# An early-fusion block on one core: larger tiled matmul groups, a narrower last chunk, and routing weights spread over partitions by DMA

## The chip, the cores and the metric

The kernel runs on one core of a Trainium2 chip. The metric is the device time of one launch in microseconds (us). The kernel before takes 1502.39 us, the median of three runs (1502.12 to 1505.99). Times inside the kernel come from one profiled execution, whose span from first to last instruction is 1502.5 us.

## The reference

Eight samples go through three blocks, each 64 features wide. First a token mixer on 1024 image tokens, without softmax; then 77 text tokens are appended (1101 tokens in all); then softmax attention; then a transformer layer with causal attention and a mixture of eight experts. Cut to what matters:

```python
# token mixer, T = 1024
q, k, v = x @ Wq + bq, x @ Wk + bk, x @ Wv + bv
y = einsum('bts,bsd->btd', gamma * (q @ k.T), v) @ Wo + bo
h = concat([where(y >= 0, y, prelu_a * y), txt], axis=1)      # 1101 tokens
# attention over all tokens
z = layernorm(h);  h = h + softmax((z Wq')(z Wk')^T / 8) z
# transformer layer on layernorm(h): 4 heads of 16, 2 key-value heads, RoPE, causal
att = softmax(where(causal, scores, -1e30));  x = x + (att @ v) @ wo.T
flat = rmsnorm(x, ln2_w);  probs = softmax(flat @ router_w.T)
tp, ti = top_k(probs, 2);  weights = tp / (sum(tp) + 1e-9), placed at ti      # [tokens, 8]
for e in range(8):                                            # each 170 wide
    hh = silu(flat @ w1[e].T) * (flat @ w3[e].T)
    out = out + weights[:, e:e + 1] * (hh @ w2[e].T)
h = h + x + out
```

## The kernel before, in words

All work on a sample is cut into five sides, which the program calls x, u, y, v and w: x is the token mixer and the first attention, u the norms and the query, key and value rows of the second, y its score maxima and the causal products, v the output projection, the norm and the routing, w the experts. Each side is a list of steps (`X_NAMES` and its fellows, lines 1919 to 1932). The five sides run at the same time on different samples. One list of turns, written out in `TURNS_OF_A_BATCH` (lines 1906 to 1915) and offset by `BEHIND` (line 1917), says which side takes its next step; `in_turns` (line 1946) walks all instruction queues but SyncE's through that one order. Each engine executes its own queue in order, and semaphores order the engines among themselves. SyncE only issues: the loads at the start, then `load` and `store` (lines 1965 to 1975), one pair of each per sample.

Tokens are nine tiles of 128 (`NT`; the last holds 77 real tokens, so 1152 columns in all), in three chunks of 384 columns (`CW`), numbered by `c`. Products that need full precision split one operand in a high and a low part and go to `both` (lines 687 to 690), two matmuls into one PSUM bank. Four places multiply two fp32 operands with an output of 64 or 32 partitions, and put two or four of them side by side in the columns of TensorE (a tiled group):

- Mixing, lines 745 to 751: value products for two key tiles, two 64-partition halves of bank `XO`. Eight key tiles for each of two halves of the tokens make 8 groups per sample. GpSimd gates each tile first (line 1271) in a ring of five buffers.
- Attention, lines 822 to 831: the same for nine key tiles of three chunks, 15 groups per sample, ring of four; GpSimd adds the exponentials up (line 1286).
- Causal products, lines 1377 to 1392: four heads of 32 partitions for one key tile, in bank `YO`. 3, 6 and 9 key tiles in the three chunks make 18 groups.
- Experts, lines 1468 to 1480: the down projection. The 8 x 170 = 1360 hidden rows lie one after another in 11 groups of up to 128 partitions (`NG`, `GW`), so a group holds rows of one, two or three experts. Pairs of groups, 18 tiled groups for three chunks.

One step of the experts (number u of 33 per sample, line 1451 on) is: two products of `both` for w1 and w3, and one matmul of a 0/1 matrix `sel` with the routing weights `wT` (line 1467), which gives each of the 128 hidden rows the weight of its own expert. ScalarE takes the silu (line 1593) and copies the spread weights out of PSUM into `hid` (line 1599); VectorE multiplies the two halves (line 1843); GpSimd multiplies by the weight (line 1897), in place in `hid`; TensorE projects down (line 1478). The routing weights are split in high and low (lines 1812 to 1814), turned by TensorE (line 1444) and copied to `wT` by ScalarE (line 1576).

Setup (lines 433 to 679) loads and turns the weights while x of the first sample runs.

## Time and profile before

| what | value |
|---|---|
| runs, median of 3 | 1502.39 us (1502.12 to 1505.99) |
| profiled execution | 1504.19 us, span 1502.5 us |
| TensorE matmul busy | 1410.3 us, 94% of the span |
| VectorE busy | 1045.4 us, 70% |
| ScalarE busy | 864.1 us, 58% |
| GpSimd busy | 814.2 us, 54% |
| mean granted TensorE clock | 0.984 of full speed |
| TensorE's share of the chain that ended last | 75% |

A matmul's duration in the profile is from its start to its modelled end and overlaps that of its neighbours, so in what follows the price of a matmul is the distance between two starts. A two-operand fp32 product leaves two records. Names such as `ring_y` are SBUF buffers, `PS` is PSUM. `issue` is waiting for nothing that the profile shows.

### The profile page before, as it was taken

The numbers are of one execution on the slowest core, as the hardware profiler recorded it, in microseconds if no ns is written. First come the engines' busy times: TensorE is split into PE (matmuls) and PEld (weight loads), VectorE is DVE, ScalarE is ACT, GpSimd is POOL, SyncE is SP. The second block draws the span as 40 slices with busy tenths as digits, with TensorE's granted clock in tenths as the row PEclk, the third lists the DMA queues.
The fourth block names the chain that finished last, engine by engine and source line by source line (L and its number), as shares of the span: only waits on it lengthen the run. The fifth ranks groups of instructions, "written<-read, shape, count | busy, mean of one in ns | idle before, by whom it ended". The sixth has DMA issues, their size and how long they took to land.

```text
span 1502.5 us, 24147 instructions
## 1 busy us (share of the span) xinstructions
PE 1410.3 (94%) x8419; PEld 965.7 (64%) x8419; DVE 1045.4 (70%) x2138; ACT 864.1 (58%) x1720; POOL 814.2 (54%) x817
## 2 busy tenths in 40 slices
PE   5686999999999999999999999999999999998888
PEld 4355666676757666676667767676666767566555
DVE  2535865886759866787758868588668877588254
ACT  3333365755657465664657555674656646673665
POOL 2543536765286634865377642956357642773145
PEclk9898999999999999999999999999999999999999
DMA  6000000000000000000000000000000000000000
GB/s 176 10 1 8 1 1 1 8 1 8 1 1 9 1 9 1 8 2 1 9 1 8 1 9 1 2 8 1 8 2 9 0 9 1 1 1 1 8 1 9
DMA packets 28489, 12.73 MB, mean 8 GB/s; under 512 B 26272, under 2 KB 27312, under 8 KB 28368
## 3 DMA queue, kind: packets, MB, share of 16 engines
q1 hardware_dynamic: 27216, 6.99, 2.2%
q10 hardware_dynamic: 1152, 4.19, 0.8%
q8 instruction: 68, 1.11, 0.3%
q14 instruction: 53, 0.43, 0.1%
HBM read 8.92 MB, written 2.25 MB: 7 GB/s over the span
## 4 chain that ended last, share of the span: by engine, by line
PE 75%; POOL 10%; DVE 8%; ACT 3%; issue 3%; SPq 1%; DMA 0%; POOLq 0%; ACTq 0%; DVEq 0%
PE PS L689 16%; PE PS L690 13%; PE PS L1390 6%; PE PS L1478 6%; PE PS L1336 6%; PE PS L684 6%; PE PS L1374 6%; PE PS L829 4%; PE PS L750 4%; POOL ring_y L1897 3%; POOL region L1286 3%; PE PS L1467 2%; DVE nmp_y L1633 2%; POOL st_u L1258 1%; PE PS L1492 1%
## 5 line engine op out<-in xcount | busy, mean ns | idle before, releaser
L1897 POOL TENSOR_TENSOR ring_y<-ring_y 128x384 f32<-128x384 f32 x264 | 279.2, 1071 | 176.8 <-DVE ring_y L1843 173.4
L1528 ACT ACTIVATE ring_y<-PS 128x768 f32<-128x768 f32 (+3 forms) x288 | 191.4, 705 | 97.1 <-PE PS L1374 95.3
L1271 POOL TENSOR_TENSOR ring<-ring,gT 128x512 f32<-128x512 f32 x128 | 163.7, 1296 | 92.3 <-ACT ring L904 92.2
L1633 DVE TENSOR_REDUCE nmp_y<-PS 128x2 f32<-128x736 f32 (+4 forms) x176 | 168.1, 993 | 41.8 <-PE PS L1336 41.3
L689 PE MATMUL PS<-fT,w_s 128*128 128x384 f32 (+1 forms) x528 | 190.5, 361 | 1.5 <-DVE nmp_y L1633 1.0
L1593 ACT ACTIVATE ring_y<-PS 128x384 f32<-128x384 f32 (+1 forms) x264 | 129.2, 489 | 100.7 <-PE PS L690 99.7
L1286 POOL TENSOR_TENSOR region<-region,ring 128x384 f32<-128x384 f32 (+1 forms) x168 | 173.9, 1035 | 23.6
L1843 DVE TENSOR_TENSOR ring_y<-PS,ring_y 128x384 f32<-128x384 f32 (+1 forms) x264 | 145.7, 552 | 48.7 <-PE PS L1467 21.1
L690 PE MATMUL PS<-fT,w_s 128*128 128x384 f32 (+1 forms) x528 | 178.7, 338 | 0.0
L1336 PE MATMUL PS<-kT,qT 128*128 128x368 f32 (+5 forms) x480 | 144.7, 386 | 8.2 <-DVE qb L1049 2.1
L1867 POOL TENSOR_SCALAR_AFFINE_SELECT ring_y<-ring_y 128x512 f32<-128x512 f32 (+1 forms) x72 | 52.9, 735 | 175.1 <-ACT ring_y L1528 175.1
L944 ACT ACTIVATE ring<-PS 128x384 f32<-128x384 f32 (+1 forms) x216 | 96.7, 486 | 85.3 <-PE PS L690 81.1
L689 PE MATMUL PS<-qa,ka 128*128 128x384 f32 (+1 forms) x344 | 141.3, 411 | 0.6 <-ACT qb L933 0.6
L904 ACT ACTIVATE ring<-PS 128x512 f32<-128x512 f32 x128 | 76.0, 602 | 106.9 <-PE PS L690 104.7
L1478 PE MATMUL PS<-ring_y,w_s 128*64 128x384 f32 (+1 forms) x528 | 122.8, 510 | 13.7 <-POOL ring_y L1897 13.7
L1374 PE MATMUL PS<-qT,kT 128*128 128x384 f32 (+1 forms) x576 | 134.3, 339 | 1.2 <-ACT qT L1504 0.7
L1599 ACT ACTIVATE ring_y<-PS 128x384 f32<-128x384 f32 (+1 forms) x264 | 130.3, 494 | 6.2 <-PE PS L1467 1.9
L689 PEld LDWEIGHTS PS<-fT,w_s 128*128 128x128 f32 (+1 forms) x528 | 98.0, 186 | 40.4 <-issue 19.7
L1336 PEld LDWEIGHTS PS<-kT,qT 128*128 128x128 f32 x480 | 84.8, 189 | 56.0 <-DVE nmp_y L1633 36.5
L1101 DVE TENSOR_REDUCE nmp<-PS 128x1 f32<-128x367 f32 x216 | 104.8, 533 | 16.4 <-PE PS L690 14.2
L1390 PE MATMUL PS<-ring_y,vv 128*32 128x384 f32 (+3 forms) x1152 | 107.4, 443 | 8.5 <-POOL ring_y L1867 4.6
L1374 PEld LDWEIGHTS PS<-qT,kT 128*128 128x128 f32 x576 | 90.8, 188 | 37.4 <-ACT ring_y L1528 14.3
(250 smaller groups left out, 3006.4 us busy)
## 6 DMA issues: line engine op xcount, KB each, us to landing
qp<-in_L_tok_d_gamma_batched ACTq DMA_DIRECT2D x4, 512.0 KB, 4.4
region<-in_x SPq DMA_DIRECT2D x8, 256.0 KB
out<-hn_y SPq DMA_DIRECT2D x8, 256.0 KB
ring_y<-in_L_ffn_w SPq DMA_DIRECT2D x4, 320.0 KB, 4.3
pair_y<-in_L_tok_d_gamma_batched ACTq DMA_DIRECT2D x2, 512.0 KB, 5.0
region<-in_L_tok_d_gamma_batched ACTq DMA_DIRECT2D x2, 512.0 KB, 7.3
region<-in_L_ffn_w SPq DMA_DIRECT2D x1, 340.0 KB, 4.0
H<-in_txt SPq DMA_DIRECT2D x8, 19.2 KB
```

What stands on the lines that cost most here:

```text
L689: pe.matmul(o, lhs[0], rhs[0], start=True, stop=False)
L690: return pe.matmul(o, lhs[1], rhs[1], start=False, stop=True)
L1271: pool.tensor_tensor(ring[:, n % 5, :], ring[:, n % 5, :], gT[:, n % NTI, half(n // NTI)], ALU.mult)\
L1286: pool.tensor_tensor(total, ring[0:key, (n - 1) % 4, 0:CW] if jt == 1 else total, ring[0:key, n % 4, 0:CW], ALU.add).then_inc(at_added, 1)
L1336: m = pe.matmul(PS[:, k, 0:wide], qT[:, p, tile(t)], kT[:, g, wide * j:wide * j + wide], start=True, stop=not last)
L1374: m = pe.matmul(PS[:, k, o:CW], kT[:, g, tile(jt)], qT[:, p, c * CW + o:(c + 1) * CW], start=True, stop=True)
L1390: pe.matmul(PS[32 * n:32 * n + 32, YO, keep:CW], vv[0:key, jt, n // 2, :], ring_y[0:key, 4 * (v // 2 % 2) + n, keep:CW], start=(jt == 0), ...
L1478: pe.matmul(PS[C * h:C * h + C, YO, 0:CW], w2_s[0:GW[i], i, :], hid[0:GW[i], (NG * c + i) % 4, :], start=(i == h), stop=(i >= NG - 2))\
L1528: act.activation(heads_of(u // 2)[0:key, :, p, keep:CW], PS[0:key, k:k + 2, keep:CW], ACT.Exp, scale=HD ** -0.5).then_inc(bx_exp, 1)
L1633: dve.tensor_reduce(dst, PS[:, k:k + 2, 0:(wide if t else P)], AX.X, ALU.max, negate=True)\
L1843: dve.tensor_tensor(ring_y[0:gw, 2 + u % 2, :], PS[0:gw, k, 0:CW], ring_y[0:gw, u % 2, :], ALU.mult)\
L1897: pool.tensor_tensor(hid[:, u % 4, :], ring_y[:, 2 + u % 2, :], hid[:, u % 4, :], ALU.mult)\
```

## The change

1. The tiled groups become larger. Mixing takes four key tiles at a time (4 groups per sample), with a ring of six; attention four and then five (6 groups), with a ring of eight 384-column buffers in the same memory; the causal products two key tiles (2, 3 and 5 groups in the chunks, 10 in all), with three sets of buffers; the experts four, four and three (9 groups), with eight buffers in `hid`. 29 groups per sample instead of 59.
2. The third chunk is 334 columns wide instead of 384 (`WIDTH`) in attention, causal products and experts.
3. The matmul with `sel`, the copy out of PSUM and the high and low split of the weights go. Instead `wT` is written to DRAM (`w_rows`) by a DMA per part of the tokens, and for each step u one DMA per expert in the group (`owners`: 18 DMAs for the 11 groups, so 54 per sample) reads an expert's row back onto all partitions that belong to it. They are issued on SyncE's queue three steps ahead (`AHEAD`); a buffer is refilled after its down projection (`e_part`).
4. SyncE now walks the common order too, so its loads and stores stand in line with those DMAs.
5. TensorE starts the experts after `f_cols`, no longer after `w_cols`. Buffers of the setup are laid elsewhere, the `sel` loads go, `qk` shares memory with `hi_lo_u` (one more wait, on `b_slot`).
6. A new order of turns; `BEHIND` becomes u 47, y 77, v 88, w 72.

```diff
+WIDTH = [CW, CW, (T - 2 * CW + 1) // 2 * 2]
...
+        w_rows = nc.dram_tensor("w_rows", (B, NE, TP), F32, kind="Internal").ap()
...
-        ring = sb("ring", [P, 5, HALF])
+        ring = sb("ring", [P, 6, HALF])
+        ring_a = ring[:, :, :].rearrange("p a b -> p (a b)").rearrange("p (a b) -> p a b", b=CW)
...
-        ring_y = sb("ring_y", [P, 8, CW])
-        hid = ring_y[:, 4:8, :]
+        ring_y = sb("ring_y", [P, 12, CW])
+        hid = ring_y[:, 4:12, :]
...
+        HIDS, AHEAD = 8, 3
+
+        def owners(g):
+
+            first = P * g // HID
+            return [(e, max(0, HID * e - P * g), min(GW[g], HID * (e + 1) - P * g))
+                    for e in range(first, NE) if HID * e < P * g + GW[g]]
...
-                    if s % 2:
+                    if s % 4 == 3:
 
                         pe.wait_ge(gated, upto(gated, m + 1))
-                        for i in (s - 1, s):
+                        for i in range(s - 3, s + 1):
...
-                    if jt % 2 or jt == NT - 1:
+                    if jt in (3, NT - 1):
 
                         pe.wait_ge(at_exp, upto(at_exp, n - 1))
-                        for i in ((jt - 1, jt) if jt % 2 else (jt,)):
+                        for i in range(0 if jt == 3 else 4, jt + 1):
...
-                    if last:
-
-                        if jt == 0:
+                    if last and (jt % 2 or jt == 3 * c + 2):
+
+                        keys = (jt - 1, jt) if jt % 2 else (jt,)
+                        if keys[0] == 0:
...
-                        for n in range(NH):
-                            pe.matmul(PS[32 * n:32 * n + 32, YO, keep:CW], vv[0:key, jt, n // 2, :],
-                                      ring_y[0:key, 4 * (v // 2 % 2) + n, keep:CW], start=(jt == 0),
-                                      stop=(jt == 3 * c + 2)).then_inc(bv_part, 1)
+                        for j in keys:
+                            keep, _ = kept(c, j)
+                            key, heads = KEYS[j], 4 * ((v // 2 - jt + j) % 3)
+                            for n in range(NH):
+                                pe.matmul(PS[32 * n:32 * n + 32, YO, keep:WIDTH[c]], vv[0:key, j, n // 2, :],
+                                          ring_y[0:key, heads + n, keep:WIDTH[c]], start=(j == 0),
+                                          stop=(j == 3 * c + 2)).then_inc(bv_part, 1)
...
-                    pe.wait_ge(w_cols, upto(w_cols, 3 if u else 2))
+                    pe.wait_ge(f_cols, upto(f_cols, 3 if u else 2))
...
-                    k = yr.next()
-                    banks.fill(k, e_weigh, upto(e_weigh, u + 1))
-                    pe.matmul(PS[0:GW[g], k, 0:CW], sel[:, gs], wT[:, cols(c)], start=True, stop=True).then_inc(e_sum, 1)
...
-                    if g % 2 or g == NG - 1:
+                    if g % 4 == 3 or g == NG - 1:
 
                         pe.wait_ge(e_hid, upto(e_hid, v + 1))
-                        for i in ((g - 1, g) if g % 2 else (g,)):
+                        for i in range(g // 4 * 4, g + 1):
...
-                    act.activation(hid[0:GW[g], u % 4, :], PS[0:GW[g], k, 0:CW], ACT.Copy).then_inc(e_weigh, 1)
...
-                dve.tensor_copy(r(wp[:, ts, 0:NE]), wt_p).then_inc(w_split, 1)
-                dve.wait_ge(w_split, upto(w_split, 2 * n + 1))
-                dve.tensor_tensor(r(wp[:, ts, NE:16]), wt_p, wp[:, ts, 0:NE], ALU.subtract).then_inc(w_split, 1)
...
+                        sp.wait_ge(w_cols, upto(w_cols, part.chunks[-1] + 1))
+                        sp.dma_start(w_rows[b, :, cs], wT[:, cs]).then_inc(w_out[part.n], 16)
...
+        def experts_sync(sp, names, b):
+            upto = counts(b)
+
+            def weights(u):
+                c, g = u // NG, u % NG
+                if u == 0:
+
+                    sp.wait_ge(bv_part, upto(bv_part, 2 * len(CAUSAL)))
+                if u in (0, 2 * NG):
+                    done = w_out[u // (2 * NG)]
+                    sp.wait_ge(done, upto(done, 16))
+                if u >= HIDS:
+
+                    sp.wait_ge(e_part, upto(e_part, u - HIDS + 1))
+                for e, p0, p1 in owners(g):
+                    sp.dma_start(hid[p0:p1, u % HIDS, 0:WIDTH[c]],
+                                 w_rows[b, e:e + 1, c * CW:c * CW + WIDTH[c]].broadcast_to([p1 - p0, WIDTH[c]]))\
+                        .then_inc(e_weigh[u % HIDS], 16)
...
                         pool.wait_ge(e_mul, upto(e_mul, u + 1))
-                        pool.wait_ge(e_weigh, upto(e_weigh, u + 1))
-
-                        pool.tensor_tensor(hid[:, u % 4, :], ring_y[:, 2 + u % 2, :], hid[:, u % 4, :], ALU.mult)\
+                        pool.wait_ge(e_weigh[u % HIDS], upto(e_weigh[u % HIDS], weighed(u)))
...
-        BEHIND = {"x": 0, "u": 43, "y": 77, "v": 82, "w": 68}
+        BEHIND = {"x": 0, "u": 47, "y": 77, "v": 88, "w": 72}
```

## Rows read from the trace of the kernel before

**Rows 1.** The page: busy time by engine; the chain's shares by engine.
```profile
PE 1410.3 (94%) x8419; PEld 965.7 (64%) x8419; DVE 1045.4 (70%) x2138; ACT 864.1 (58%) x1720; POOL 814.2 (54%) x817
...
PE 75%; POOL 10%; DVE 8%; ACT 3%; issue 3%; SPq 1%; DMA 0%; POOLq 0%; ACTq 0%; DVEq 0%
```

**Rows 2.** Windows; columns: stretch, its us, busy us (count) by engine, clock, DMA.
```profile
0.00:60.40 60.40, 40.10 (x217) 27.20 (x218) 21.13 (x57) 23.49 (x42) 27.37 (x33) 1.00 0.43 116
60.40:191.60 131.20, 102.88 (x510) 72.31 (x511) 78.27 (x159) 44.49 (x92) 55.06 (x53) 0.87 0.01 3
191.60:1237.90 1046.30, 1025.63 (x6236) 704.62 (x6235) 780.59 (x1567) 639.56 (x1278) 606.62 (x600) 1.00 0.02 4
1237.90:1446.60 208.70, 192.61 (x1210) 129.00 (x1210) 140.79 (x301) 122.58 (x238) 92.14 (x99) 0.98 0.01 3
1446.60:1502.50 55.90, 49.05 (x251) 32.60 (x250) 24.65 (x56) 34.01 (x71) 32.98 (x33) 0.96 0.03 6
```

**Rows 3.** Timeline of VectorE: the mixer's result, samples 2, 3 and 8.
```profile
191.63 0.69 DVE L1066 TENSOR_TENSOR region<-PS,bo_row 128x512 f32<-128x512 f32 x1 [5.16 <-PE PS L759]
366.02 0.69 DVE L1066 TENSOR_TENSOR region<-PS,bo_row 128x512 f32<-128x512 f32 x1 [1.71 <-PE PS L759]
1237.86 0.69 DVE L1066 TENSOR_TENSOR region<-PS,bo_row 128x512 f32<-128x512 f32 x1 [1.72 <-PE PS L759]
```

**Rows 4.** Timeline of TensorE around one expert step; first column is the start.
```profile
1463.61 0.34 PE L690 MATMUL PS<-fT,w_s 128*128 128x384 f32 x1
1463.79 0.34 PE L1467 MATMUL PS<-hi_lo_y,sel 128*128 128x384 f32 x1
1464.06 0.86 PE L1478 MATMUL PS<-ring_y,w_s 80*64 80x384 f32 x2
1464.85 0.44 PE L689 MATMUL PS<-fT,w_s 128*128 128x384 f32 x1
```

**Rows 5.** Timeline of TensorE: two tiled groups in a row.
```profile
706.86 1.08 PE L750 MATMUL PS<-ring,region 128*64 128x512 f32 x4
707.77 1.46 PE L1478 MATMUL PS<-ring_y,w_s 128*64 128x384 f32 x6
709.16 0.33 PE L684 MATMUL PS<-ident,qp 128*128 128x128 f32 x1
```

**Rows 6.** Timeline of TensorE: full-width matmuls of 512 columns.
```profile
704.31 0.39 PE L689 MATMUL PS<-qa,ka 128*128 128x512 f32 x1
704.54 0.39 PE L690 MATMUL PS<-qb,ka 128*128 128x512 f32 x1
```

**Rows 7.** Costliest groups of the experts' side; busy us, mean ns, idle before.
```profile
L1897 POOL TENSOR_TENSOR ring_y<-ring_y 128x384 f32<-128x384 f32 x264 | 279.2, 1071 | 176.8 <-DVE ring_y L1843 173.4
L1843 DVE TENSOR_TENSOR ring_y<-PS,ring_y 128x384 f32<-128x384 f32 (+1 forms) x264 | 145.7, 552 | 48.7 <-PE PS L1467 21.1
L1599 ACT ACTIVATE ring_y<-PS 128x384 f32<-128x384 f32 (+1 forms) x264 | 130.3, 494 | 6.2 <-PE PS L1467 1.9
```

**Rows 8.** Groups by form: the weight split, and two others that meet GpSimd.
```profile
L1814 DVE TENSOR_TENSOR wp<-wt,wp 128x24 fp32r<-128x24 f32 x8 | 7.4, 923 | 0.3
L1814 DVE TENSOR_TENSOR wp<-wt,wp 128x48 fp32r<-128x48 f32 x8 | 6.5, 807 | 0.3
L1789 DVE TENSOR_TENSOR pair_y<-pair_y,tri 128x192 f32<-128x192 f32 x8 | 8.3, 1038 | 0.3
L1789 DVE TENSOR_TENSOR pair_y<-pair_y,tri 128x384 f32<-128x384 f32 x8 | 4.8, 597 | 0.3
```

**Rows 9.** Chain of waits, start of the run.
```profile
45.49 0.53 POOL qp L493
46.04 0.23 DVE identr L637
46.41 2.01 DVE sel L640 x3
76.42 12.13 DVE nmp L1101 x27
```

**Rows 10.** Transfers: two queues over the run; packets of one store, 1400 to 1403.
```profile
q1 hardware_dynamic: 27216, 6.99, 2.2%
q10 hardware_dynamic: 1152, 4.19, 0.8%
DMA packets 1128, 0.28 MB, mean 94 GB/s; under 512 B 1128, under 2 KB 1128, under 8 KB 1128
```

**Rows 11.** Issues on SyncE's queue, and the page's median us to landing.
```profile
20.45 0.42 SPq L438 DMA_DIRECT2D hi_lo_u<-in_L_ffn_wk  x1
20.91 0.42 SPq L438 DMA_DIRECT2D hi_lo_u<-in_L_ffn_wv  x1
...
bo_row<-in_L_tok_bo SPq DMA_DIRECT2D x1, 32.0 KB, 3.5
ring_y<-in_L_ffn_w SPq DMA_DIRECT2D x4, 320.0 KB, 4.3
```

**Rows 12.** GpSimd's expert multiply, one sample in mid-run and the last: ns, first and last start.
```profile
L1897 POOL TENSOR_TENSOR ring_y<-ring_y x33: 993/1012/1388, 790.1 to 879.6; 128x384 f32<-128x384 f32 x33
...
L1897 POOL TENSOR_TENSOR ring_y<-ring_y x33: 992/1007/1127, 1446.6 to 1495.0; 128x384 f32<-128x384 f32 x33
```

More of the change, by code:

```diff
@@ L76, in early_fusion_kernel @@
         tri = sb("tri", [P, NE * NE])
-        sel = sb("sel", [P, NG * P], FR)
         gT = sb("gT", [P, NTI, T_IMG])
@@ L137, in early_fusion_kernel @@
         hn_u = second.take(P, 6, C)
-        qk = second.take(P, 6, 96)
         rotated = Region(region, 2112)
@@ L461, in first_loads @@
             load(sin[:, :, :], c_sin)
-            for i, part in enumerate(sel_f):
-                load(part, c_sel[:, HALF * i:min(HALF * i + HALF, NG * P)])
             load(tri[:, :], c_tri)
@@ L505, in first_sets @@
             put(ones[:, :], 1.0)
-            put(f(sel[:, :]), 0.0)
             put(kp[:], 0.0)
@@ L637, in setup_vector @@
             dve.tensor_copy(identr[:, :], ident[:, :])
-            dve.tensor_copy(above[:, :], above_f)
-            for i, part in enumerate(sel_f):
-                last = dve.tensor_copy(sel[0:16, HALF * i:min(HALF * i + HALF, NG * P)], part)
-            last.then_inc(p_consts, 1)
+            dve.tensor_copy(above[:, :], above_f).then_inc(p_consts, 1)
             yield "consts"
@@ L938, in mix_scalar @@
                     act.wait_ge(at_sum, upto(at_sum, n + 1))
-                    if n >= 4:
-                        act.wait_ge(av_part, upto(av_part, n - 3))
-                        act.wait_ge(at_added, upto(at_added, added(n - 4)))
-                    key = KEYS[n % NT]
-                    act.activation(ring[0:key, n % 4, 0:CW], PS[0:key, k, 0:CW], ACT.Exp, scale=C ** -0.5)\
+                    if n >= 8:
+                        act.wait_ge(av_part, upto(av_part, n - 7))
+                        act.wait_ge(at_added, upto(at_added, added(n - 8)))
+                    key, wide = KEYS[n % NT], WIDTH[n // NT]
+                    act.activation(ring_a[0:key, n % 8, 0:wide], PS[0:key, k, 0:wide], ACT.Exp, scale=C ** -0.5)\
                         .then_inc(at_exp, 1)
@@ L1851, in experts_vector, with mix_sync @@
             yield "back"
+        def mix_sync(sp, names, b):
+            for i, name in enumerate(names):
+                if i == len(names) - 1 and b + 1 < B:
+                    sp.wait_ge(h2_rows, counts(b)(h2_rows, NC3))
+                    sp.dma_start(xin, x[b + 1:b + 2, :, :, :].rearrange("a o (t p) f -> p (a o t) f", p=P)).then_inc(x_in, 16)
+                    sp.dma_start(H[0:LAST, NTI, :], txt[b + 1:b + 2, :, :].rearrange("a t f -> (a t) f")).then_inc(x_in, 16)
+                yield name
@@ new lines, in post_sync @@
+        def post_sync(sp, names, b):
+            upto = counts(b)
+            routed = 0
+            for i, name in enumerate(names):
+                routed += name == "route"
+                for part in PARTS:
+                    if routed == 16 * (part.n + 1) and names[i - len(part.chunks):i + 1] == ["route"] + ["turn"] * len(part.chunks):
+                        cs = slice(P * part.t0, P * (part.t0 + part.m))
+                        sp.wait_ge(w_cols, upto(w_cols, part.chunks[-1] + 1))
+                        sp.dma_start(w_rows[b, :, cs], wT[:, cs]).then_inc(w_out[part.n], 16)
+                yield name
@@ new lines, in experts_sync @@
+        def experts_sync(sp, names, b):
+            upto = counts(b)
+            def weights(u):
[11 more added lines that the diff above has]
+                        .then_inc(e_weigh[u % HIDS], 16)
+            experts = 0
+            for i, name in enumerate(names):
+                if name == "expert":
+                    u, experts = experts, experts + 1
+                    for v in range(u, u + AHEAD + 1) if u in (0, 2 * NG) else [u + AHEAD]:
+                        if v < NC3 * NG and (v < 2 * NG or u >= 2 * NG):
+                            weights(v)
+                if i == len(names) - 1:
+                    sp.wait_ge(e_rows, upto(e_rows, NC3))
+                    sp.dma_start(out[b:b + 1, 0:T_IMG, :].rearrange("a (t p) f -> p (a t) f", p=P), hn_y[:, 0:NTI, :])\
+                        .then_inc(stored, 16)
+                    sp.dma_start(out[b:b + 1, T_IMG:T, :].rearrange("a t f -> (a t) f"), hn_y[0:LAST, NTI, :])\
+                        .then_inc(stored, 16)
+                yield name
@@ L2042, in _constants @@
         "c_sin": table(np.sin(emb)),
-        "c_sel": sel,
         "c_tri": tri,
```

154 lines of the change are left out of this document (71 added, 83 removed), and 16 rows, old and new, of the table TURNS_OF_A_BATCH.

## The prediction

> **What bounds the kernel now.** I read the page first: TensorE is busy 94% of the span and holds 75% of the chain that ended last; GpSimd follows with 10%, VectorE with 8% [rows 1]. An average over stages does not say where TensorE waits, so windows came next. They show four stages [rows 2]. In the long one, 191.6 to 1237.9 us, TensorE is busy 1025.63 of 1046.3 us at full clock; VectorE is busy 780.59 (75%), ScalarE 61%, GpSimd 58%. Before it lies a start-up in which TensorE is idle 49 us, behind it a drain of 208.7 us at 92%, and the last sample's experts alone, 55.9 us. Third, the timeline of one line that runs once per sample (the end of the mixer): from 366.02 to 1237.86 us are five samples, 174.4 us each, and 191.63 to 366.02 is the same 174.4 [rows 3]. So the kernel is six equal periods of 174.4 us between a head of 191.6 and a tail of 264.6 us, and in the periods TensorE's idle time is (1046.3 - 1025.6)/6 = 3.4 us each. Whatever takes TensorE time out of a period shortens it, as long as no other engine steps in.
>
> **The price of a matmul** is the distance of two starts. At 384 columns that is 1463.79 - 1463.61 = 0.18 us, more closely 0.174 [rows 4]; at 512 it is 704.54 - 704.31 = 0.23 us [rows 6]. The slope is (0.23 - 0.174)/128 = 0.44 ns per column.
>
> A tiled group has a price of its own beyond its columns. The group in rows 4 has one slot (a slot is one fp32 product of 384 columns, with one, two or four products side by side). The matmul before it would be through at 1463.97; the next full-width one starts at 1464.85: 0.88 us [rows 4]. In rows 5 an expert group of two slots follows another tiled group directly and takes 707.77 to 709.16 = 1.39 us; the group ahead of it, one slot of 512 columns, took 0.91 with no full-width matmul behind it, which scaled to 384 is 0.68 at most [rows 5]. With a slot of 0.65 to 0.68, going into and out of the tiled form costs 0.88 - 0.65 = 0.23 to 0.20 us. I take 0.22 per group that disappears. Bounds: nothing, if the price belonged to the slot and not to the group, and 0.88 - 0.5 x 0.68 = 0.54 if the joined slots overlapped by half; the rows lie near 0.22.
>
> **What goes from TensorE.**
> - The weight matmul: 33 per sample, 264 in all, at 0.174: 5.7 us per period, 45.9 in all. It comes back nowhere on TensorE.
> - Tiled groups: 59 - 29 = 30 per sample at 0.22: 6.6 per period, 53 in all.
> - Width: 50 columns less in the third chunk. Full-width matmuls: experts 11 x 4 = 44, attention 9 x 2 = 18, causal 7 key tiles x 2 pairs x 2 = 28 (the two narrow ones stay at 256 columns): 90 x 50 x 0.44 ns = 2.0 us. Slots: 6 + 5 + 9 = 20; a slot's slope is 0.68/384 = 1.8 ns per column at most, so 20 x 50 x 1.6 ns = 1.6 us. Together 3.6 per period, 29 in all.
>
> Sum: 15.9 us per period, 128 us in all. Of the 128, six periods hold 95, the head 7.5 and the tail 25.
>
> **What goes from the others.** ScalarE loses 264 copies of 0.494 us, 130 us [rows 7]. VectorE loses the two steps of the split, 13.9 us for the subtraction and a little for the cast [rows 8], and 50 columns of a third of the L1843 rows, some 5 us. GpSimd keeps its 264 multiplies of 1071 ns [rows 7] and sheds 13% of a third of them, 1.4 us per sample. They hide behind TensorE in the periods, so I book nothing for them; they are slack.
>
> **What is added, and what hides it.** 54 small DMAs per sample plus two writes. SyncE issues one in about 0.46 us (20.91 - 20.45) [rows 11], so 25 us of a 160 us period, on a queue that waits nearly all the time now. Each group's weights are 128 rows of 1536 bytes. The two queues of the page give a packet price: 0.022 x 16 x 1502.5 / 27216 = 19 ns at 257 bytes and 0.008 x 16 x 1502.5 / 1152 = 167 ns at 3.6 KB [rows 10], so about 75 ns at 1536 bytes. Spread over 16 engines a group costs 0.6 us. But the spread is not even. One store moves 1024 and then 77 rows in 1128 packets [rows 10]: 27 are left over, 16 + 11, one completion per engine used, and 11 is the largest divisor of 77 up to 16. By that, the 86 rows of group 1 run on 2 engines (43 each), the 82 and 46 rows of group 6 too (41 + 23), 124 rows on 4; the 11 groups put 228 rows on the busiest engine: 17 us in a full chunk, 15 in the narrow one, 49 us per sample. The page "DMA: Bandwidth & Descriptors" of the Trainium skill (section "Why a DMA increments its semaphore by 16 and not by 1") states this rule for the number of engines; the trace agrees, by the 27 packets. With an even spread the sum would gain about 8 us in the last sample's experts, and nothing elsewhere.
>
> Waiting for the weights is GpSimd alone, at L1897; behind it on its queue stand the gates of the mixer and the adds of the attention, for which TensorE waits. The row nearest to a weights DMA is a 32 KB broadcast that landed 3.5 us after its issue, and 320 KB took 4.3 [rows 11]. The 33 steps of a sample in mid-run spread over 790.1 to 879.6 us, 2.7 us a step [rows 12]; with three steps of lead that is 8 us, less where steps bunch, and the silu and the multiply (about 0.49 and 0.55 us [rows 7]) come first in any case. I take this as hidden in the periods, with up to 4 us of GpSimd waiting per sample in its 42% of idle time. Without that cover each late microsecond counts once, at most. The first refill of a buffer waits for the down projection of the group eight steps back, which the larger group delays by up to two steps; that lead is inside the same three steps. The x load, in line on SyncE now, waits for the same event as before; what can stand behind its wait is the weights of one or two steps.
>
> **The period.** 174.4 - 15.9 = 158.5 us if TensorE's idle time stays at 3.4. It will not quite: VectorE's 130.1 us per period [rows 2] become about 127, 80% of the new period instead of 75%. Its rows also depend on what GpSimd does: the same comparison step takes 1038 ns for 192 elements in one part and 597 ns for 384 in the other [rows 8], so moving it can cost or give half a microsecond each. Bounds for the change of idle time: -2 (ScalarE is freed, rings are deeper) and +7 us (TensorE would wait where VectorE is dense: norms and routing of two samples meet at the turn of a period). I take +2: period 160.5, a gain of 13.9, six times: 83 us.
>
> **The head.** 7.5 us of TensorE, of which a third lies where VectorE leads the chain (12.13 us of maxima [rows 9]): 5. The three `sel` casts on that chain, 2.01 us [rows 9], go too. Gain 7.
>
> **The tail.** 25 us of TensorE: 9.3 in the last sample's experts, 15.7 before them at 92% busy: gain 14. The last experts took 1446.6 to 1495.0, 48.4 us [rows 12]. TensorE would need 39 of it, GpSimd 22 x 1.02 + 11 x 0.9 = 32, the busiest DMA engine 49. Bounds 0 and -9; the transfers decide, so I take a gain of 1.
>
> Sum: 1504.2 (the profiled execution) - 83 - 7 - 15 = 1399. That execution lies 1.8 us above the median of the runs, so 1397 us.
>
> **The rivals.**
> 1. *VectorE becomes the bound in a stretch of each period.* TensorE loses +7 instead of +2 us per period: 1397 + 6 x 5 = 1427 us. For it: VectorE's 80%, its chains of dependent steps. Against: it is idle 20% even so, and its steps without a reader close by can slip. Chance 0.14.
> 2. *Joined groups give nothing*, the price belongs to the slot: +50 us, 1447. Against: rows 5, where a second slot costs less than a group alone. Chance 0.05.
> 3. *The uneven DMAs hold up the experts in every sample.* GpSimd then waits some 8 us per sample that TensorE cannot fill: 1397 + 7 x 8 = 1453. For it: where the steps bunch, a chunk's 17 us on one engine come close to what 11 steps last (at the 1.5 us a step of the last sample, 16 us [rows 12]). Against: 8 buffers, and 49 us per sample in a stage of 89.5 us. Chance 0.07.
> 4. *Slower.* No two weights DMAs overlap: each reads DRAM right behind the last and lands before the next moves. 54 per sample then set the period, and it decides from 174.4/54 = 3.2 us per DMA. At the 3.5 us of the nearest row it is 189 us: 1504 + 8 x 15 = 1621 us. Against: 320 KB in 4.3 us are far more rows than one such DMA, and those transfers were issued every 1 to 2 us. Chance 0.04.
> 5. *Everything is cashed*, TensorE's idle time falls by 2 us instead: 1397 - 6 x 4 = 1373. Chance 0.08.
> That the change leaves the time within 0.3% (4.5 us, about what a measurement of this kernel can tell from no change) needs two of these at once: 0.01.
>
> **How the numbers follow.** My forecast has 0.61, its own range 1380 to 1414 us. Rival 1 and part of rival 5 bring it to about 0.8, so the range is 1372 to 1434 us. Faster by over 0.3%: all but rival 4 and the even case, 0.95; within: 0.01; slower: 0.04.
>
> **What would show it.** The distance of two mixer ends (rows 3 again) is 160.5 us; 166 speaks for rival 1 or 3. Rivals 1 and 3 part by what GpSimd's L1897 waited for: VectorE's multiply, or a DMA into `hid`. A group of two slots between full-width matmuls takes 1.5 us, of four slots with the 64-wide halves (two slots) the same; 1.76 would confirm rival 2. The last L1897 should spread over 47 to 49 us; 40 would say that the DMAs are spread evenly. TensorE's busy time should be near 1410 - 128 = 1282 us, and the clock full in the periods. The forecast is wrong if TensorE's idle time per period is over 8 us.

## The result, and the profile after

The changed kernel takes 1416.2 us, the median of 4 runs (1412.24 to 1420.12), against 1504.2 us for the kernel before, measured beside it (4 runs). The ratio is 0.9415, with a 95% interval from 0.9384 to 0.9446: 88 us less. The forecast was 1397 us with a range of 1372 to 1434 us. The time is in the range, and 19 us above the forecast.

The profiled execution took 1415.97 us. From the page, the busy time by engine and the chain's shares by engine; and the windows (stretch, its us, busy us and count by engine, clock, DMA share, GB/s), cut where [rows 2] were cut:

```profile
PE 1287.4 (91%) x8155; PEld 941.3 (67%) x8155; DVE 1004.4 (71%) x2103; ACT 718.6 (51%) x1456; POOL 797.1 (56%) x816
...
PE 65%; DVE 10%; POOL 7%; DMA 6%; ACT 5%; issue 5%; SPq 2%; POOLq 0%; ACTq 0%; DVEq 0%
...
0.00:58.80 58.80, 38.84 (x217) 27.78 (x218) 18.04 (x54) 23.91 (x42) 25.38 (x31) 0.97 0.42 118
58.80:189.10 130.30, 96.92 (x511) 72.65 (x512) 77.47 (x160) 42.80 (x92) 54.52 (x54) 0.88 0.01 3
189.10:1157.90 968.80, 935.43 (x6030) 686.86 (x6029) 750.33 (x1542) 530.05 (x1080) 596.30 (x600) 0.99 0.14 42
1157.90:1357.20 199.30, 177.79 (x1186) 127.28 (x1187) 135.38 (x297) 102.45 (x205) 89.57 (x100) 0.97 0.12 36
1357.20:1414.20 57.00, 38.43 (x215) 26.75 (x214) 23.17 (x54) 19.39 (x39) 31.29 (x33) 0.97 0.35 105
```

The mixer's result of samples 2 and 8, as in [rows 3]:

```profile
189.07 0.69 DVE L1076 TENSOR_TENSOR region<-PS,bo_row 128x512 f32<-128x512 f32 x1 [5.22 <-PE PS L768]
1157.90 0.69 DVE L1076 TENSOR_TENSOR region<-PS,bo_row 128x512 f32<-128x512 f32 x1 [5.51 <-PE PS L768]
```

So a period is (1157.90 - 189.07)/6 = 161.5 us instead of 174.4, 77.4 us in all six; the head is 2.6 us shorter, the tail 8.3. In the periods TensorE's busy time fell by 1025.6/6 - 935.4/6 = 15.0 us each, its idle time rose from 3.4 to 5.6.

What TensorE waited for in the six periods. Each row gives what waits, for whom, us in total, times, longest; first the kernel before, then the changed one:

```profile
PE PS L1478 <- POOL ring_y L1897: 10.0, 12, 0.9
PE PS L684 <- DVE hi_lo_u L1200: 3.6, 6, 0.6
PE PS L1390 <- POOL ring_y L1867: 1.9, 6, 0.6
```

```profile
PE PS L1404 <- POOL ring_y L1921: 6.1, 12, 1.1
PE PS L698 <- ACT fT L1564: 5.9, 6, 1.1
PE PS L1491 <- POOL ring_y L1953: 4.3, 9, 0.7
PE PS L698 <- DVE ring_y L1842: 4.2, 6, 0.7
PE PS L693 <- DVE hi_lo_u L1211: 3.8, 4, 1.0
```

Two waits of the changed kernel in one period, from TensorE's timeline (start, duration, what it waited for in brackets):

```profile
744.86 0.45 PE L698 MATMUL PS<-fT,w_s 128*128 128x384 f32 x1 [0.70 <-DVE ring_y L1842]
...
748.98 0.36 PE L698 MATMUL PS<-side_s,fT 128*128 128x256 f32 x1 [1.13 <-ACT fT L1564]
```

L1491 is the down projection and L1404 the causal products. At the down projection TensorE waits less than before. At the causal products, whose groups now need the masks of two key tiles, at the products of v with `side_s` (output projection and router, for ScalarE's `fT`) and at the experts' first products (for a bank that VectorE has not yet emptied at L1842) it waits more. Each of these waits is short and recurs once or twice in every period.

The last sample's experts, and GpSimd's waits there, as in the last row of [rows 12]:

```profile
L1953 POOL TENSOR_TENSOR ring_y<-ring_y x33: 883/992/1053, 1357.2 to 1406.8; 128x384 f32<-128x384 f32 x20, 128x334 f32<-128x334 f32 x10, 80x384 f32<-80x384 f32 x2, 80x334 f32<-80x334 f32 x1
its engine sat idle before it (us, times) until:
  DMA ring_y<-w_rows: 10.4, 7
```

They spread over 49.6 us (48.4 before), and GpSimd waited 10.4 us for the weights' DMAs.

### The profile page after: what moved, and what is told of

It reads as the page before. It is cut to its first block, busy times and chain, and to the rows that moved or that the text cites. A ratio compares the mean times of both kernels' runs of the same rounds, so it can differ in the third digit from the quotient of the medians.

```text
span 1414.2 us, 23459 instructions
## 1 busy us (share of the span) xinstructions
PE 1287.4 (91%) x8155; PEld 941.3 (67%) x8155; DVE 1004.4 (71%) x2103; ACT 718.6 (51%) x1456; POOL 797.1 (56%) x816
## 4 chain that ended last, share of the span: by engine, by line
PE 65%; DVE 10%; POOL 7%; DMA 6%; ACT 5%; issue 5%; SPq 2%; POOLq 0%; ACTq 0%; DVEq 0%
PE PS L698 13%; PE PS L699 12%; PE PS L1348 6%; PE PS L1404 6%; DMA ring_y<-w_rows 6%; PE PS L1491 5%; PE PS L1386 5%; PE PS L693 5%; PE PS L759 4%; PE PS L839 4%; POOL region L1298 3%; ACT ring_y L1541 3%; DVE nmp_y L1640 2%; SPq L1888 1%; POOL st_u L1269 1%
## 5 line engine op out<-in xcount | busy, mean ns | idle before, releaser
L1953 POOL TENSOR_TENSOR ring_y<-ring_y 128x384 f32<-128x384 f32 (+3 forms) x264 | 268.3, 1036 | 171.4 <-DVE ring_y L1842 151.9
L1541 ACT ACTIVATE ring_y<-PS 128x668 f32<-128x668 f32 (+5 forms) x288 | 179.9, 671 | 99.9 <-PE PS L1386 98.6
L1606 ACT ACTIVATE ring_y<-PS 128x384 f32<-128x384 f32 (+3 forms) x264 | 123.0, 477 | 198.8 <-PE PS L699 169.9
L698 PE MATMUL PS<-fT,w_s 128*128 128x384 f32 (+2 forms) x528 | 187.5, 357 | 7.4 <-DVE ring_y L1842 4.9
L1298 POOL TENSOR_TENSOR region<-region,ring 128x384 f32<-128x384 f32 (+2 forms) x168 | 172.1, 1025 | 22.3 <-ACT ring L954 1.1
L699 PE MATMUL PS<-fT,w_s 128*128 128x384 f32 (+2 forms) x528 | 175.2, 334 | 0.0
L1842 DVE TENSOR_TENSOR ring_y<-PS,ring_y 128x384 f32<-128x384 f32 (+3 forms) x264 | 136.9, 530 | 32.9 <-ACT ring_y L1606 27.2
L1386 PE MATMUL PS<-qT,kT 128*128 128x334 f32 (+2 forms) x576 | 130.9, 334 | 7.1 <-ACT ring_y L1541 4.7
L698 PE MATMUL PS<-qa,ka 128*128 128x384 f32 (+2 forms) x344 | 133.5, 389 | 0.6 <-ACT qb L943 0.6
L698 PEld LDWEIGHTS PS<-fT,w_s 128*128 128x128 f32 (+1 forms) x528 | 99.0, 188 | 44.4 <-issue 21.4
L1491 PE MATMUL PS<-ring_y,w_s 128*64 128x384 f32 (+2 forms) x528 | 105.6, 489 | 19.6 <-POOL ring_y L1953 19.6
L699 PEld LDWEIGHTS PS<-fT,w_s 128*128 128x128 f32 (+1 forms) x528 | 99.4, 188 | 1.3
L1404 PE MATMUL PS<-ring_y,vv 128*32 128x334 f32 (+5 forms) x1152 | 89.2, 422 | 8.7 <-POOL ring_y L1921 8.6
```

The lines of the kernel that those rows point to most:

```text
L698: pe.matmul(o, lhs[0], rhs[0], start=True, stop=False)
L699: return pe.matmul(o, lhs[1], rhs[1], start=False, stop=True)
L1298: pool.tensor_tensor(total, ring_a[0:key, (n - 1) % 8, 0:wide] if jt == 1 else total, ring_a[0:key, n % 8, 0:wide], ALU.add).then_inc(at_a ...
L1386: m = pe.matmul(PS[:, k, o:WIDTH[c]], kT[:, g, tile(jt)], qT[:, p, c * CW + o:c * CW + WIDTH[c]], start=True, stop=True)
L1404: pe.matmul(PS[32 * n:32 * n + 32, YO, keep:WIDTH[c]], vv[0:key, j, n // 2, :], ring_y[0:key, heads + n, keep:WIDTH[c]], start=(j == 0), s ...
L1491: pe.matmul(PS[C * h:C * h + C, YO, 0:WIDTH[c]], w2_s[0:GW[i], i, :], hid[0:GW[i], (NG * c + i) % HIDS, 0:WIDTH[c]], start=(i == h), stop= ...
```

## Experiments

Twelve kernels ran, each timed beside the kernel before. All are made from the changed kernel. Experiments 1 to 7 and 9 alter one thing in it, 8 and 10 to 12 several. First the terms of the sum, one at a time.

**1. Even DMAs.** The borders between experts are rounded to multiples of 16 rows, so at each border up to 8 rows get the neighbouring expert's weight.

```diff
+            edge = lambda e: (HID * e + 8) // 16 * 16
+            own = [(e, max(0, edge(e) - P * g), min(GW[g], edge(e + 1) - P * g)) for e in range(NE)]
```

> The changed kernel with the borders between experts in a group rounded to multiples of 16 rows, so that each weights DMA can be spread evenly (some hidden rows get a neighbour expert's weight). Theory A (few engines carry the uneven DMAs, and only the last sample's experts feel it): GpSimd's 10.4 us of waiting for DMA in the last sample fall to under 3, its 33 multiplies spread over 40 to 42 us instead of 49.6, the period stays 161.5, in all 7 to 10 us faster than the changed kernel (1416). Rival B (the wait is the latency of one DMA, whatever its spread): within 3 us of 1416, the wait stays near 10. Rival C (they also cost in the periods): period 158 to 160 and 15 us or more faster.

Measured: 1406.7 us (1405.4 to 1408.7), ratio 0.9354 [0.9334, 0.9373]. The last experts, as in the fence above:

```profile
L1954 POOL TENSOR_TENSOR ring_y<-ring_y x33: 884/1002/1110, 1355.2 to 1397.5; 128x384 f32<-128x384 f32 x20, 128x334 f32<-128x334 f32 x10, 80x384 f32<-80x384 f32 x2, 80x334 f32<-80x334 f32 x1
its engine sat idle before it (us, times) until:
  DVE ring_y L1843: 11.5, 8
```

The spread is 42.3 us, and no DMA is waited for. The periods are 161.0 us. That is theory A: the uneven split costs 9.5 us, 7.3 of them in the last sample's experts. The periods, where DMAs do stand in the chain, are 0.5 us shorter each, and even that lies in TensorE's busy time (932.0 us for 935.4 in all six), not in its idle time (34.0 for 33.4). In the changed kernel a piece of `DMA ring_y<-w_rows` of 8.4 us stands in the middle of a period's chain, and making it even gained next to nothing there: a chain names one of several nearly equal paths.

This bears out the rule cited in the prediction from the Trainium skill ("DMA: Bandwidth & Descriptors", section "Why a DMA increments its semaphore by 16 and not by 1"): only the divisibility of the row counts was changed, and the last experts took 42.3 us instead of 49.6.

**2. The same by another layout, with the whole computation kept.** The hidden rows are permuted: ten groups hold the first 160 rows of every expert, with borders at multiples of 32, the eleventh the last 10 rows of all eight. The loads of the setup follow.

```diff
-            first = P * g // HID
-            return [(e, max(0, HID * e - P * g), min(GW[g], HID * (e + 1) - P * g))
-                    for e in range(first, NE) if HID * e < P * g + GW[g]]
+            if g == NG - 1:
+                return [(e, 10 * e, 10 * e + 10) for e in range(NE)]
+            first = P * g // MAIN
+            return [(e, max(0, MAIN * e - P * g), min(P, MAIN * (e + 1) - P * g))
+                    for e in range(first, NE) if MAIN * e < P * g + P]
...
```

> The hidden rows of the eight experts are laid out anew: ten groups of 128 rows hold the first 160 rows of each expert, with borders at multiples of 32 rows, and the eleventh group the last 10 rows of each of the eight experts. The output is the same up to the order of the sums. Every weights DMA of the ten groups then moves 32, 64, 96 or 128 rows, and by the rule of the largest divisor it uses all 16 engines; the busiest engine gets 88 rows per chunk instead of 228, but there are 24 DMAs per chunk instead of 18. Theory A (uneven DMAs cost the last sample's experts 7 to 9.5 us, as in the run with rounded borders): last experts 42 to 43 us, the head 0 to 5 us longer by more loads in the setup, time 1407 to 1412 us, ratio to before 0.936 to 0.939. Theory B (the number of DMAs counts, 144 more in all at 0.46 us of SyncE each): SyncE comes late in the periods, which then are 162 us or more, and the time is 1416 us or more.

Measured: 1406.8 us (1406.67 to 1406.98), ratio 0.9347 [0.9333, 0.9361]. Last experts 1355.1 to 1397.5, 42.4 us; periods 161.1. Theory A. The 144 additional DMAs cost nothing that can be seen. This version keeps the whole computation and beats both kernels.

**3. Width.** The third chunk has 384 columns again.

```diff
-WIDTH = [CW, CW, (T - 2 * CW + 1) // 2 * 2]
+WIDTH = [CW, CW, CW]
```

> The changed kernel with the third chunk at 384 columns again. Theory A (TensorE's columns count in full in the periods): 3.6 us per period, 25 to 29 us slower than 1416. Rival B (in the third chunk other engines or the transfers set the pace): under 12 us slower.

Measured: 1453.0 us (1450.5 to 1454.6), ratio 0.966 [0.9636, 0.9685]. The periods are 165.5 us, 4.0 more, 3.3 of them busy time (my sum: 3.6), the last experts 53.8 instead of 49.6. In all it is 37 us, where the sum had 29 and theory A 25 to 29: the width is worth rather more than the sum has.

**4. A matmul back.** One full-width matmul per expert step is added where the weight matmul stood; nobody reads its result.

```diff
                     banks.fill(k, e_silu, upto(e_silu, u + 1))
+                    pe.matmul(PS[0:GW[g], k, 0:wide], w1_s[:, 0, gs], fc[0], start=True, stop=True)
```

> The changed kernel with one more full-width matmul ahead of the two for w1 in each expert step, 264 in all, overwritten by the next (the weight matmul's TensorE time put back, and nothing else of it). Theory A (TensorE bound in the periods, the last sample's experts bound by transfers): 33 x 0.17 = 5.6 us per period, 36 to 44 us slower than 1416, and the last sample's experts no more than 3 us longer. Rival B (other engines share the bound): under 30 us slower, with less idle time of TensorE.

Measured: 1436.9 us (1436.1 to 1437.2), ratio 0.9552 [0.9535, 0.957]. That is 20.7 us for 264 matmuls that by the sum are worth 46. The window of the six periods:

```profile
188.70:1174.60 985.90, 959.98 (x6228) 717.08 (x6227) 748.87 (x1541) 532.11 (x1080) 594.17 (x600) 1.00 0.14 41
```

A period is 164.3 us, 2.9 longer: busy time +4.1, idle time -1.2. That is rival B: part of the matmul falls into time in which TensorE had nothing to do. Another part is the clock. The periods of the changed kernel hold 13.6 us at half speed (experiment 7), those of this run none; with TensorE busy 90% of such a stretch that is about 1 us of busy time per period (an estimate: 13.6 x 0.9 / 2 / 6) which the added matmul does not show.

**5. Less work for VectorE.** The routing's tie break is left out (the comparison for equality, its product with a triangle, the sum).

```diff
-                step(dve.tensor_tensor(c4[1], other, own, ALU.is_equal))
...
-                step(dve.tensor_tensor(cmp[1], cmp[1], every(tri[:, :], m0), ALU.mult))
...
-                step(dve.tensor_tensor(cmp[0], cmp[0], cmp[1], ALU.add))
```

> The changed kernel without the routing's tie break (the second comparison, its product with a triangle and its sum are left out; two equal probabilities would be ranked alike). VectorE does 34 us less, 4.3 us per sample. Theory A (in the periods VectorE's dense stretch takes part in setting the time, which is where 2 us of TensorE's idle time came in): periods 159.5 to 160.5, time 1402 to 1409 us. Theory B (VectorE has slack where the routing stands, and TensorE's sum alone sets the period): within 3 us of the changed kernel, 1413 to 1419 us.

Measured: 1413.6 us (1413.0 to 1414.1), ratio 0.9402 [0.938, 0.9425]. VectorE's busy time fell by 39.6 us, the time by 2.6, which is within the scatter of the changed kernel (1412.2 to 1420.1); periods 161.2. Theory B: where the routing stands, VectorE has slack. The run says nothing of VectorE's norms, which stand elsewhere in the period.

**6. Causal groups small again.** 64 more tiled groups.

```diff
-                    if last and (jt % 2 or jt == 3 * c + 2):
+                    if last:
...
-                        keys = (jt - 1, jt) if jt % 2 else (jt,)
+                        keys = (jt,)
```

> Only the causal products go back to one key tile per tiled group (18 per sample instead of 10, 64 more in all); all else as changed. Theory A (0.22 us per group): 14 us, time 1430, ratio 0.951, periods 163.3. Theory B (the price belongs to the waits at the causal products, each of which now comes a step earlier than its exponential is ready): 1445 us or more, with TensorE's idle time 3 us or more per period above that of the changed kernel.

Measured: 1439.2 us (1435.2 to 1440.8), ratio 0.9559 [0.9541, 0.9576]. Window of the six periods:

```profile
187.80:1174.60 986.80, 950.04 (x6030) 681.45 (x6029) 759.64 (x1541) 533.63 (x1080) 594.88 (x600) 0.99 0.14 41
```

The time lies between the two theories, the idle time with A: a period has 8 groups more and is 164.5 us, 3.0 longer, of which 2.4 are busy and 0.6 idle time. That is 0.30 us of busy time and 0.37 us of time per group, where I had 0.22 with bounds of 0 and 0.54. In windows of 2 us the periods of this run show 17.0 us at half speed, 3.4 more than those of the changed kernel, which is some 0.03 us of the 0.30 (an estimate, as in experiment 4).

**7 and 8. The experts' groups small again, and all groups small again.** In 7 the down projections go back to pairs of groups, 72 more tiled groups. In 8 mixing, attention and causal products go back too, 240 more.

```diff
-                    if g % 4 == 3 or g == NG - 1:
+                    if g % 2 or g == NG - 1:
...
-                        for i in range(g // 4 * 4, g + 1):
+                        for i in ((g - 1, g) if g % 2 else (g,)):
...
```

> Only the experts' down projections go back to pairs of groups (18 tiled groups per sample instead of 9, 72 more in all); all else as changed. Theory A (a price of 0.22 us per tiled group on TensorE, nothing else): 16 us, time 1432, ratio 0.952, periods 163.5. Theory B (of the 120 us that all ungrouped places cost together, most is at the experts, whose groups now stand earlier and wait for GpSimd, with half-speed stretches of TensorE behind the waits): 1450 us or more, periods 166 or more, half-speed stretches in them.

> The changed kernel with its tiled groups cut back to the sizes of before in all four places, 240 more groups; buffers, width, DMAs and order stay. Theory A (going into and out of the tiled form has a price per group, 0.22 us): TensorE busy plus idle grow by 240 x 0.22 = 53 us, less what hides in the head and tail, so 40 to 53 us slower than 1416, period 167 to 168. Rival B (the price belongs to the slot): within 5 us of 1416. Rival C (large groups make others wait, small ones give that back): 10 to 30 us slower.

Measured: 7 took 1503.0 us (10 runs, 1501.2 to 1504.8), ratio 0.9987 [0.9977, 0.9996], 87 us above the changed kernel. 8 took 1536.2 us (1533.4 to 1538.7), ratio 1.0213 [1.0189, 1.0237], about 2% slower than the kernel before, and beyond what any of its theories expected. A price of a group cannot do this: at 0.37 us, 72 groups are 27 us. The trace of 7 shows what does. First TensorE's timeline (start, duration, idle time before it in brackets, who ended it), then windows of TensorE's clock, then its largest wait in the six periods:

```profile
260.34 0.44 PE L698 MATMUL PS<-fT,w_s 128*128 128x384 f32 x1 [0.72 <-DVE ring_y L1842]
260.63 0.34 PE L699 MATMUL PS<-fT,w_s 128*128 128x384 f32 x1
264.76 1.55 PE L1491 MATMUL PS<-ring_y,w_s 128*64 128x384 f32 x4 [3.79 <-POOL ring_y L1953]
...
269.60 0.52 PE L698 MATMUL PS<-fT,w_s 128*128 128x384 f32 x1
269.92 0.52 PE L699 MATMUL PS<-fT,w_s 128*128 128x384 f32 x1
...
230.00:264.00 34.00, 30.23 (x198) 20.39 (x197) 22.49 (x47) 16.88 (x41) 30.37 (x33) 1.00 0.13 43
264.00:277.70 13.70, 12.27 (x42) 9.03 (x43) 5.75 (x15) 1.97 (x4) 6.37 (x7) 0.50 0.23 67
...
PE PS L1491 <- POOL ring_y L1953: 40.0, 18, 3.8
```

TensorE stands idle for 3.8 us ahead of an early down projection, because a pair wants its hidden rows sooner than the turns, made for groups of four, have had GpSimd multiply them: GpSimd is at the attention's adds and a norm until 261.9 us and only then multiplies. The clock falls to its lower level (1.2 GHz, 0.50 in the row) during this idle time and stays there for 13.7 us, in which one matmul of 384 columns starts 0.32 us after the other (269.60 to 269.92) instead of 0.174 [rows 4]. Such a stretch of 13.6 or 13.7 us stands in each of the six periods. That is theory B for 7. In the periods of the kernel before the mean clock is 1.00 [rows 2].

In the periods of the changed kernel there are two stretches at 0.50, of 6.8 us each:

```profile
584.70:591.50 6.80, 6.13 (x24) 4.82 (x25) 6.29 (x14) 1.47 (x3) 6.51 (x7) 0.50 0.20 49
1069.40:1076.20 6.80, 6.13 (x23) 4.42 (x24) 6.46 (x14) 1.47 (x3) 6.55 (x7) 0.50 0.22 54
```

No such wait stands ahead of them. In the 30 us before 584.7 the only wait of TensorE is 0.7 us long; the same wait stands in all six periods, and in four of them the clock stays up. What let it fall in these two is not shown.

By the windows of the six periods (1044.9 us, TensorE busy 980.3) a period of 7 is 174.2 us: idle time +5.2, busy time +7.5 us, of which 9 groups at 0.3 would be 2.7. The rest, 4.8, is about what the lower clock costs: each period holds 13.7 us of it, where the changed kernel has 2.3 on average, and (13.7 - 2.3) x 0.9 / 2 is 5 us, an estimate.

The Trainium skill ("TensorE: Matmul & The Clock Gate", section "HAM oscillation — how this bites in real kernels") describes the same pattern for waits on DMAs, a clock that falls in every iteration. In experiment 7 the trace agrees, with a wait for GpSimd (3.8 us, then the row at 0.50, in every period); the two stretches of the changed kernel are not of this pattern.

**9 and 10. The order.** The changed kernel with the turns and offsets of before; in 10 with pairs at the experts besides (the diff of 7).

```diff
-            "u2 v1 w3 u2 v1 u1 x1 u2 v1 u1 v1 u6 w3 u1 x1 u3 v1 u3 v1 u1 v1 u1 w1 v1 w1 v1 w1 v1 u1 x1 v1 u1 "
+            "u4 w1 u2 w2 u2 x1 u2 w2 u1 v1 u1 v2 w1 u1 v1 x1 w1 v1 w1 u3 v1 u5 v1 u1 w1 v1 w1 x1 u1 w1 v1 x1 "
...
-        BEHIND = {"x": 0, "u": 47, "y": 77, "v": 88, "w": 72}
+        BEHIND = {"x": 0, "u": 43, "y": 77, "v": 82, "w": 68}
```

> The changed kernel with the order of turns and the offsets of the kernel before; groups, width and DMAs as changed. Theory A (the order is worth little by itself, TensorE's sum sets the period): 1416 to 1425 us, periods 161.5 to 162.5. Theory B (the order is what lets TensorE use the shorter sums: with the old one the larger groups wait for their last operand): 1440 to 1470 us, periods 165 to 169, TensorE's idle time per period 8 to 12 us with its busy time unchanged at 156.

> Large groups and old order as in the run of 1512 us, but the down projections of the experts in pairs again, as the old order has them. Theory A (what the old order loses lies at the experts, where four products now wait for the last multiply: TensorE waited 63.5 us there in the profiled run, against 19.6 with the new order): the waits fall to about 20 us, and the time to 1440 to 1465 us, in spite of 72 more groups. Theory B (the loss is spread over all sides, the order being late everywhere): 1490 us or more.

Measured: 9 took 1511.7 us (1507.3 to 1514.8), ratio 1.0051 [1.0034, 1.0069]; 10 took 1497.4 us (1494.5 to 1498.6), ratio 0.9958 [0.9939, 0.9978]. With its old order the change would have gained nothing. TensorE's waits in the six periods of 9:

```profile
PE PS L1491 <- POOL ring_y L1953: 41.2, 24, 3.7
PE PS L1404 <- POOL ring_y L1921: 13.5, 24, 1.1
PE PS L693 <- DVE hi_lo_y L1724: 11.2, 12, 1.5
```

In 9 a period is 174.6 us with 14.8 idle. The down projections hold the largest part, but going back to pairs there brought 14 us and not 50 to 70: the loss is spread over three places. That is theory B for both, for 9 beyond its numbers (1440 to 1470 us, 8 to 12 us idle).

**11 and 12. The fourth cell, and the weights alone.** In 11 groups and order are those of before, and weights by DMA and width those of after. In 12 the width is 384 too, so of the change only the weights by DMA are left, with the buffers, waits and place in SyncE's queue that belong to them.

> The fourth cell of a table of two by two: the tiled groups of the kernel before AND its order of turns and offsets, but the weights by DMA and the 334-column chunk of the changed kernel. (Small groups with the new order took 1536 us, large groups with the old order 1512, both new 1416.) Theory A (each order fits its own group sizes; what the weight matmul and the width take from TensorE is then cashed): 1504 - 46 - 29 = 1429 us, periods 165, no half-speed stretches in them. The joined groups with the new order would then be worth 13 us together, instead of the 53 of my sum. Theory B (the old order needs the weight matmul as cover: without it the down projections wait for GpSimd): 1455 us or more, with waits of TensorE at the down projection of 40 us or more.

> Tiled groups, order of turns and 384-column chunks as in the kernel before; of the change only the weights by DMA (no weight matmul, no copies by ScalarE, no split) and its buffers. Theory A (the weight matmul's 46 us of TensorE are cashed as my sum has it, and it is the narrower chunk that gave little with small groups): 1504 - 46 = 1458 to 1470 us, periods 169. Theory B (the weight matmul also stood as work between the multiply and the down projection; without it, in the old order, TensorE waits at the down projection, 38 us in the run with small groups against 13.7 before, so the edit gives little by itself, and with the 29 to 37 us of the width one arrives at the 1464 us of that run): 1490 to 1502 us, waits at the down projection of 30 us or more.

Measured: 11 took 1464.4 us (1463.1 to 1464.7), ratio 0.9738 [0.9719, 0.9758], TensorE waiting 38.3 us at the down projection over the whole run (13.7 before). 12 took 1489.7 us (1488.9 to 1491.3), ratio 0.9899 [0.9875, 0.9924]. Both go with theory B, at its edge. The table of two by two, in us (weights by DMA and 334 columns in all four):

| | order of before | new order |
|---|---|---|
| groups of before | 1464.4 | 1536.2 |
| large groups | 1511.7 | 1416.2 |

Each new part without the other costs 47 and 72 us; together they gain 48. For 12, the window and the waits of the six periods:

```profile
189.30:1219.90 1030.60, 995.43 (x6037) 671.05 (x6037) 767.71 (x1542) 555.95 (x1080) 605.48 (x600) 1.00 0.14 41
...
PE PS L1491 <- POOL ring_y L1953: 19.0, 24, 1.6
PE PS L693 <- DVE hi_lo_u L1211: 7.5, 6, 1.3
```

Without the weight matmul TensorE is busy (1025.6 - 995.4)/6 = 5.0 us less per period, but idle 2.4 us more: at the down projection it now waits for GpSimd twice as long as before (19.0 against 10.0 us), at `hi_lo_u` too (7.5 against 3.6). The edit gives 16 us instead of the 46 of the sum. Experiment 4 is the same thing from the other side.

Late weights could lengthen that wait too: in the six periods of 12 GpSimd sat idle for their DMAs 10 times, 10.5 us in all. The order in time speaks against it. In each period TensorE's three longest waits at the down projection (about 1.6, 0.9 and 0.4 us) are over before GpSimd first waits for a DMA; in the third they end at 609.7, 614.1 and 629.9 us, and GpSimd's first wait for a DMA ends at 650.8. With the old order and an even split no kernel ran, so what late weights cost elsewhere in 9, 11 and 12 (GpSimd waits 13.6, 14.2 and 10.5 us for them in six periods, 6.0 in the changed kernel) is not separated from the order.

## Why the prediction came out as it did, step by step

Against the kernel before in the same job, the three runs 12, 11 and the changed kernel make a ladder: weights by DMA -16.0 us, width -22.9 (37 in experiment 3, with large groups and the new order), groups with their order -49.1, together -88.0. My terms on TensorE were 46, 29 and 53 = 128 us, of which I cashed 105.

- **What bounds the kernel, and six equal periods:** right. TensorE's share of the chain fell from 75% to 65%, but each of the six is within 0.5 us of 161.5.
- **TensorE's busy time:** 15.9 us less per period by the sum, 15.0 by the windows; 1287 in all, 1282 forecast. The terms: width 3.3 us busy and 4.0 of time per period where I had 3.6 of work; a group 0.30 us busy and 0.37 of time where I had 0.22 (experiment 6); the weight matmul 5.0 us busy for 5.7. With 0.30 for all 30 groups the three would add up to 17.3 us, so the price of the causal groups does not hold for all; the half-speed stretches take back about 1. Rival 2 is out: a group of two slots between full-width matmuls takes 759.60 to 761.04 = 1.44 us from its own start, and 1.54 from the end of the matmul ahead of it (759.33 + 0.17), the measure that gave 0.88 for one slot and would give 1.76 for rival 2:

```profile
759.33 0.34 PE L699 MATMUL PS<-fT,w_s 128*128 128x384 f32 x1
759.60 1.51 PE L1491 MATMUL PS<-ring_y,w_s 128*64 128x384 f32 x8
761.04 0.40 PE L698 MATMUL PS<-fT,w_s 128*80 128x384 f32 x1
```

- **TensorE's idle time, +2 us per period:** the size was right (+2.1), the reason only in part. I named VectorE where norms and routing meet. Taking routing work from VectorE gave 2.6 us in the whole run (experiment 5), so the routing is not it. The rows name GpSimd's masks, ScalarE's `fT` and VectorE's product of the experts. Whether the crowd of norms shifts these is not settled; no run tried it.
- **The period:** 161.5 for 160.5, a gain of 77.4 for 83. This is 5.6 of the 17 us that the gains fall short.
- **The head:** 2.6 for 7. TensorE's busy time there fell by 1.3 + 6.0 = 7.2 us (7.5 forecast), but its waits took it up: between 59 and 190 us it waited longer for `hi_lo_u` (6.2 against 4.3 us), for `qp` (4.7 against 3.4) and at L817 (4.0 against 2.2, where the profile names nobody). The failing step is "of which a third lies where VectorE leads": nearly two thirds of TensorE's saving did not arrive, 3.2 us of it behind two products of VectorE. The `sel` casts are gone (2.01 us) and the first stage is 1.6 us shorter, but the second, with 6.0 us less work, only 0.9.
- **The tail before the last experts:** 9.4 for 14. Busy time fell by 14.8 (15.7 forecast), idle time rose by 5.4. I carried the gain over at 92%, without the term for more idle time that I gave the periods.
- **The last experts:** the mechanism was right. They spread over 49.6 us for 47 to 49, so the stage is 1.1 us longer where I had booked 1 us less. That the uneven DMAs hold it is shown: an even spread gave 7.3 us there (8 forecast) and 9.5 in all.
- **The offset** between profiled execution and median: 1.8 us forecast; here the two differ by 0.2. That is 2 of the 19 us.
- **The weights in the periods hidden behind three steps of lead:** right. GpSimd waited 6.0 us for them in six periods, and an even split gave at most 0.5 us per period (experiment 1). Rival 3 falls with it. Rival 4 falls by experiment 2, with 72 weights DMAs per sample instead of 54 at the same period. Rival 1 (166 us) did not come; rival 5 neither.
- **What I did not see:** I booked the new order at nothing, and added the edits up as if each had its worth by itself. The table shows that they have not: the order is worth 95 us with large groups and -72 with small ones. A rival was missing: that the groups' work is saved and given back as waits and as half-speed stretches behind them; the runs put that case at 1497 to 1536 us (experiments 7 to 10).

So the total was near because the parts were matched to each other. No row of mine showed that the new order fits the larger groups; that it does was luck for the forecast. The shortfall has one pattern in all three stretches: TensorE's busy time fell as the sum said (within 1 us per period), and a seventh (periods) to two thirds (head) of it came back as short waits for VectorE, GpSimd and ScalarE.

## What to carry to other kernels

Where the order of the queues is written out, take work off the bounding engine and re-time the order as one change: run the two-by-two of work and order before crediting either. A matmul that stands ahead of a wait can be worth less than its duration (the edit that took it out gave 16 us for 46 here), and a wait behind which TensorE's clock falls costs far more than itself (3.8 us, then 13.7 us at 0.50); look for 0.50 in windows of the clock before comparing busy times of two runs. Where nothing hides small DMAs, make their numbers of partitions multiples of 16 (7.3 us in the last sample here).

## What the runs showed of the hardware that I had not expected

- The clock fell in an idle stretch of 3.8 us of TensorE and stayed at 0.50 for 13.7 us, in which full-width matmuls started 0.32 us apart instead of 0.174; a stretch of this length stood in every period of experiment 7. Mean clock over the run: 0.946 against 0.978. In the changed kernel it fell twice for 6.8 us with no wait over 0.7 us in the 30 us before, and in four periods with the same wait it did not.
- Each tiled group of the causal products costs 0.30 us of TensorE's busy time beyond its matmuls, at groups of one slot (experiment 6).
- The weights DMAs of experiment 2 landed in 2.8 to 3.3 us (medians of the page, by size) whether they carried 48 or 192 KB, and 72 of them in a period of 161 us cost nothing that can be seen.
